# Four stored copies of the rows of B and C, each read by 32 partitions

### Which function is being tuned?

```python
x_dbl = xi @ x_proj_w
delta, Bm, Cm = jnp.split(x_dbl, [DT_RANK, DT_RANK + D_STATE], axis=-1)
delta = softplus(delta @ dt_proj_w + dt_proj_b)
deltaA = exp(delta[..., None] * A)
deltaB_u = delta[..., None] * Bm[:, :, None, :] * xi[..., None]
def step(state, inputs):
    dA_t, dBu_t, C_t = inputs
    state = dA_t * state + dBu_t
    return state, einsum('bdn,bn->bd', state, C_t)
```

### Which lines change?

The scratch holds the 32 rows of a chunk four times. SyncE starts four stores instead of one and waits for all of them. Each read takes the source of partitions 0 to 31 from the first copy, of 32 to 63 from the second, and so on. Sizes, pieces and the order of the reads stay.

```diff
+COPIES = 4
...
-    bc_scratch = nc.dram_tensor("bc_scratch", (CHUNKS, BC, SEQ), F32, kind="Internal").ap()
+    bc_scratch = nc.dram_tensor("bc_scratch", (CHUNKS, COPIES, BC, SEQ), F32, kind="Internal").ap()
...
+            def spread(dst, q, lo, hi):
+
+                src = bc_scratch[q, :, lo:hi].unsqueeze(1).broadcast_to([COPIES, P // COPIES, hi - lo, SEQ])
+                return sp.dma_start(dst, src)
+
             for q in range(CHUNKS):
                 sp.wait_ge(bc_rows_ready, q + 1)
-                sp.dma_start(bc_scratch[q], bc_rows[RANK:XP, :]).then_inc(bc_stored, 16)
-                sp.wait_ge(bc_stored, 16 * (q + 1))
+                for c in range(COPIES):
+                    sp.dma_start(bc_scratch[q, c], bc_rows[RANK:XP, :]).then_inc(bc_stored, 16)
+                sp.wait_ge(bc_stored, 16 * COPIES * (q + 1))
                 for i, (lo, hi) in enumerate(BC_PIECES):
                     before = (q - 1) * UNITS + hi // 2
                     if q:
                         sp.wait_ge(dBu_ready, before)
-                    sp.dma_start(b_all[:, lo:hi, :], bc_scratch[q, lo:hi].partition_broadcast(P)).then_inc(b_in[i], 16)
+                    spread(b_all[:, lo:hi, :], q, lo, hi).then_inc(b_in[i], 16)
                     if q:
                         sp.wait_ge(prod_ready, before)
-                    sp.dma_start(c_all[:, lo:hi, :],
-                                 bc_scratch[q, NST + lo:NST + hi].partition_broadcast(P)).then_inc(c_in[i], 16)
+                    spread(c_all[:, lo:hi, :], q, NST + lo, NST + hi).then_inc(c_in[i], 16)
...
-                        act.wait_ge(bc_stored, 16 * n)
+                        act.wait_ge(bc_stored, 16 * COPIES * n)
```

### What did one profiled run look like?

How to read it: one execution, slowest core, us unless ns; L and a number is a source line. 1 busy time by engine, 2 the same in 40 slices (tenths; PEclk the granted TensorE clock), 3 DMA queues, 4 the chain that set the end, 5 groups by cost and what they waited for, 6 DMA issues and landing times.

```text
span 182.1 us, 3245 instructions; the slowest of 8 cores (179.8 to 182.1 us)
## 1 busy us (share of the span) xinstructions
PE 170.0 (93%) x1172; PEld 147.1 (81%) x1172; DVE 115.2 (63%) x245; ACT 108.6 (60%) x190; POOL 53.6 (29%) x38
## 2 busy tenths in 40 slices
PE   6977999998999989899999889999999999999994
PEld 6976999897989979777554778976957589999993
DVE  1329367444016799869999969998989666322112
ACT  2257343328999998998748957599771202433330
POOL 1436550002000027625677011566465410000000
PEclk9999999999999999999999999999999999999999
DMA  2899860000002799400005899300000000000000
GB/s 66 199 296 312 208 144 2 4 0 4 2 7 44 126 189 376 193 0 4 0 7 87 93 176 430 139 2 0 5 0 2 0 0 4 29 0 4 0 0 29
DMA packets 11167, 14.48 MB, mean 80 GB/s; under 512 B 2320, under 2 KB 7824, under 8 KB 10640
## 3 DMA queue, kind: packets, MB, share of 16 engines
q1 hardware_dynamic: 11152, 14.28, 29.9%
HBM read 13.95 MB, written 0.33 MB: 78 GB/s over the span
## 4 chain that ended last, share of the span: by engine, by line
PE 59%; ACT 11%; issue 9%; DVE 7%; DMA 5%; POOL 5%; DVEq 1%; SPq 1%; POOLq 0%; ACTq 0%
PE oP L754 23%; PE yb L721 10%; PE hP L740 7%; PE hP L742 6%; PE hP L741 6%; DMA x_all<-in_L_attn_x 5%; PE front L673 4%; POOL prod L316 4%; ACT L326 4%; ACT dA L420 3%; ACT hT L345 3%; PE yb L718 1%; POOL rstd L307 1%; DVE convw_sb L537 1%; DVE x_all L604 1%
## 5 line engine op out<-in xcount | busy, mean ns | idle before, releaser
L754 PE MATMUL oP<-w_sb,hT 128*128 128x128 f32 x512 | 66.5, 277 | 3.3 <-DVE x_all L604 2.8
L754 PEld LDWEIGHTS oP<-w_sb,hT 128*128 128x128 f32 x512 | 62.3, 192 | 7.7 <-issue 6.5
L345 ACT ACTIVATE hT<-hP 128x512 f32<-128x512 f32 x64 | 37.6, 597 | 44.0 <-PE hP L742 39.2
L316 POOL TENSOR_TENSOR prod<-state,c_all 128x1024 f32<-128x1024 f32 x16 | 37.9, 2367 | 51.9 <-DVE dBu L614 51.8
L604 DVE SCALAR_TENSOR_TENSOR x_all<-oP,combine_w,x_all 128x128 f32<-128x128 f32 x64 | 21.7, 347 | 40.2 <-PE oP L754 39.7
L740 PE MATMUL hP<-lnT_hi,w_hi 128*128 128x256 f32 x128 | 41.4, 323 | 2.6 <-ACT hT L345 1.3
L623 DVE TENSOR_TENSOR_SCAN state<-dA,dBu 128x1024 f32<-128x1024 f32 x16 | 36.5, 2282 | 0.3
L742 PE MATMUL hP<-lnT_hi,w_lo 128*128 128x256 f32 x128 | 36.0, 282 | 0.0
L741 PE MATMUL hP<-lnT_lo,w_hi 128*128 128x256 f32 x128 | 36.0, 281 | 0.0
L721 PE MATMUL yb<-prod,ident 128*128 128x512 f32 x64 | 30.2, 596 | 0.2 <-POOL prod L316 0.2
L326 ACT ACT_TABLE_LOAD x22 | 28.2, 1283 | 1.3 <-PEq L770 0.7
(11 more groups left out here) (76 smaller groups left out, 96.1 us busy)
## 6 DMA issues: line engine op xcount, KB each, us to landing
dA<-in_L_ffn_w SPq DMA_DIRECT2D x8, 256.0 KB, 6.8
w_sb<-in_L_ffn_w SPq DMA_DIRECT2D x8, 256.0 KB, 7.0
b_all<-bc_scratch SPq DMA_DIRECT2D x2, 1024.0 KB, 15.0
c_all<-bc_scratch SPq DMA_DIRECT2D x2, 1024.0 KB, 14.0
b_all<-bc_scratch SPq DMA_DIRECT2D x4, 256.0 KB, 8.4
c_all<-bc_scratch SPq DMA_DIRECT2D x4, 256.0 KB, 11.6
b_all<-bc_scratch SPq DMA_DIRECT2D x2, 512.0 KB, 14.3
c_all<-bc_scratch SPq DMA_DIRECT2D x2, 512.0 KB, 13.2
```

Of the source, the lines that this page charges most:

```text
L316: pool.tensor_tensor(prod[:, u % NPROD], state[:, u % NSTATE], c_all[:, 2 * k:2 * k + 2].unsqueeze(2).broadcast_to([P, 2, HALVES, SEQ]), A ...
L345: act.activation(hT[:, i % HT_BUFS, a * HK:(a + 1) * HK], hP[:, a], ACT.Gelu).then_inc(gelu_done, 1)
L754: ins = pe.matmul(oP[:, t, 0:C], hT[:, i % HT_BUFS, k, t * P:(t + 1) * P], w2_sb[:, e, k, :], start=k == 0, stop=k == KF - 1)
```

### How long did it take before?

| what | value |
|---|---|
| time, median of 3 runs | 183.29 us (183.14 to 183.36) |
| time of the profiled execution | 183.89 us |
| its span, core 7 (slowest; all cores 179.8 to 182.1) | 182.1 us |
| busy share PE, DVE, ACT, POOL | 93%, 63%, 60%, 29% |
| chain that ended last | PE 59%, ACT 11%, issue 9%, DVE 7%, DMA 5%, POOL 5% |
| DMA: moved, mean rate | 14.48 MB, 80 GB/s |
| store of the rows (`bc_scratch<-bc_rows`), issue to landing | 1.5 us, 32 KB |
| reads of 256, 512, 1024 KB of B, median issue to landing | 8.4, 14.3, 15.0 us |
| the same of C | 11.6, 13.2, 14.0 us |
| VectorE's wait for the reads of B: core 7, core 5 | none, 0.7 us |

### What was predicted before the run?

The prediction took compute in a fixed order, not the reads, to bound the kernel. Reads starting 1.2 us later but 1 us or more quicker cancel within the slack, giving 183.3 us, between 182.8 and 184.4.

### Did it help?

The edit cost 17.9% of the run time.

The changed kernel takes 215.56 us (median of 5 runs, 215.16 to 217.97) against 183.33 us for the kernel before in the same comparison: a ratio of 1.179, with a 95% interval from 1.175 to 1.184, or 32.2 us more. The profiled execution's span is 216.2 us on its slowest core, core 1. The spans of the eight cores run from 203.6 to 216.2 us, so every core lost at least 20 us.

What follows compares the result with a forecast made beforehand.

Steps and rivals of the forecast that it cites:

- the time of the reads: Reads of B and C from the scratch: predicted 1 us or more quicker, cancelling a start 1.2 us later.
- its other side: Reads no faster, piece 2 of B 1.2 us later, dBu for pair 2 slips 1.1 us: 184.4 us; slower, chance 0.32.
- two of them arrive with only 0.33 and 0.08 us to spare: First chunk, slowest core: B's pieces 0 and 2 land 0.33 and 0.08 us before VectorE makes dBu from them.
- the first read starts 1.2 us later: SyncE's queue: three added stores per chunk at about 0.4 us each delay the first read to about 54.9 us.
- the slack: First chunk: spare time between landing and first use of B's pieces, 0.33 us for piece 0, 0.08 for piece 2.
- the bad case: First chunk: reads get no faster, dBu for pair 2 slips 1.1 us and the scans carry it to 184.4 us.
- the narrow source: Source all 128 partitions read at once, thought to limit small pieces to 154 GB/s against 429; four copies widen it fourfold.
- the small pieces: Small pieces of the reads, fetched at 154 GB/s with all DMA engines busy, against 429 for the larger pieces.
- The first piece of B: Piece 0 of B, first chunk, needed for dBu of pair 0: has to land in 5.6 us instead of 6.5.
- the third pair of states: Pair 2, first chunk: its dBu needs B's piece 2, 0.08 us to spare; slips 1.1 us if reads get no faster.
- faster data gives nothing back: VectorE runs in a fixed order, so data arriving faster than it can take saves no time.
- The way to the other side that I named: Reads no faster, dBu for pair 2 slips 1.1 us, the scans carry it to 184.4 us; slower, chance 0.32.

### Why was the prediction wrong?

The main cause of the outcome, 215.56 us against 183.33, is that each read of B and C ran on 4 of the 16 DMA engines. The new source is written as 4 copies x 32 partitions, and the way the repetition is written decides how many engines take part. The engines' busy share during the reads fell from about 1.0 to 0.25, the number of packets under way at once from 16 to 4, the rate from between 154 and 429 GB/s to between 84 and 103, and the last piece of C landed 40 us after its issue instead of 14. Two kernels show this from both sides. With one copy and one store, and only the repetition written as 4 x 32, the kernel took 213.62 us (the kernel before: 184.58 on that chip). With the four copies kept and the dimensions turned round to 32 x 4 it took 186.41. With eight copies written as 8 x 16 the share was 0.51 and the time 191.34: the number of engines goes with the leading dimension, 4, 8, and all 16 for 32. The second dimension went the other way, 32, 16 and 4, so these runs alone do not tell which of the two sets the number.

This is a rule of the Trainium skill, on the page "DMA: Bandwidth & Descriptors": in "Rules for kernel authors" it says that an outermost dimension of size c below 16, "e.g. a leading zero-stride broadcast of c copies", confines the whole transfer to at most c engines, and in "Why a DMA increments its semaphore by 16 and not by 1" that the number is the largest one up to 16 that divides the slowest dimension of both sides. By that, 4 against 128 partitions gives 4, 8 gives 8 and 32 gives 16; the shares measured, 0.25 to 0.26, 0.50 to 0.52 and 0.90 to 1.05, agree.

Point by point:

- The step that failed is the time of the reads. The forecast of 183.3 us took them to become 1 us or more quicker, and its other side, 184.4 us, took them to get no faster; that they could become slower stands nowhere. Behind both lay, without a word, that the reads keep all engines. I read the diff as where the bytes come from and how many stores there are, and did not look at the form of the source. The last read of a chunk took 40 us instead of 14, which is worth some 29 of the 32 us (215.56 us in all, 186.41 on another chip with the dimensions turned round).
- That nothing on the slowest core waits for the reads, and that two of them arrive with only 0.33 and 0.08 us to spare, was right, and it is why there was no cushion: in the changed kernel VectorE waited 23.5 us for B and GpSimd 14.8 us for C on the slowest core.
- That the first read starts 1.2 us later was nearly right: it started 1.4 us later. What that costs was undersized: I took it to vanish in the slack, and put it at 1.1 us for the bad case. With four stores and the old reads the kernel took 186.53 us against 184.58, 1.95 us more. In the profiled execution of that kernel, whose span is 2.2 us longer, 1.45 us are the late start reaching VectorE through the third pair of states; the other 0.7 us arose ahead of the stores, and their cause is open.
- That the narrow source is what limits the small pieces, and that four copies widen it, is not borne out. With all engines at work, four copies gave 186.41 us and one copy 186.53. The first piece of B, which I wanted in 5.6 us, took 6.8 with four copies read as 32 x 4, against 6.5 before. I had seen one core only: at 154 GB/s while the small pieces went out, at 429 later. The last section shows what its neighbour was doing.
- That faster data gives nothing back, as VectorE's order is fixed, was not put to the test, since no run made the data arrive earlier on the whole.

So even with the engines kept busy the change loses 1%: the stores delay the reads, and the copies buy nothing that could be measured. The way to the other side that I named (the reads no faster, the third pair of states late, 184.4 us) was the mechanism of that remainder, at about half its size.

TensorE's busy time rose from 170.0 to 180.3 us with the same instructions. Part of its work was done at the lower clock: after standing still from 75 to 80 us it was granted 0.50 from 80 to 85 us. It stood still in a stretch in which VectorE was waiting for B. What the lower clock adds to the end was not separated.

### What carries over to other kernels?

When a diff changes the form of a transfer, read its outermost dimension on both sides before its bytes: in this kernel a leading 4 left 12 DMA engines idle and cost 29 us, and the same data with 32 in front did not. In these profiles the sign was a DMA share that stayed near 4/16 or 8/16 while transfers were queued; the low rate at a share of 1.0 (154 GB/s) in the kernel before was something else. A read that nobody waits for may still be only a tenth of a microsecond from being waited for, as one was here (0.08 us); so compare its landing with its first use before adding work ahead of it.

### What did the hardware show that was not expected?

The low rate of the small pieces goes with what the neighbouring core is doing, and not with the number of copies of the source. In the kernel before, the windows of cores 6 and 7 over the same 4 us, and core 7 some microseconds later:

```profile
core 6: us, PE busy (x) PEld busy (x) DVE busy (x) ACT busy (x) POOL busy (x), PEclk, DMA share, GB/s
62.00:66.00 4.00, 4.00 (x35) 3.90 (x33) 3.02 (x3) 4.00 (x11) 0.00 (x0) 1.00 1.05 436
70.00:74.00 4.00, 3.73 (x33) 3.55 (x32) 3.96 (x5) 3.95 (x7) 2.38 (x1) 1.00 0.02 8
...
core 7: us, PE busy (x) PEld busy (x) DVE busy (x) ACT busy (x) POOL busy (x), PEclk, DMA share, GB/s
...
70.00:74.00 4.00, 3.72 (x33) 3.54 (x32) 3.97 (x5) 3.83 (x8) 2.38 (x1) 1.00 0.89 354
```

While core 6 reads at 436 GB/s, core 7 gets 154 (from 62 to 66 us); when core 6 is done (8 GB/s), core 7 gets 354. The other pairs go the same way in those 4 us: 401 and 223 on cores 0 and 1, 425 and 133 on 2 and 3, 407 and 166 on 4 and 5. One core of each pair is ahead, and the other makes do with 31 to 56% of its rate, its engines shown as busy all the while. Core 7 moves larger pieces later, but the size of the pieces does not explain its low rate: core 6's packets of 2 KB took 92 ns each in the mean from 58 to 62 us, while core 7's of the same size took 265 from 62 to 66 us. With four copies and the source written as 32 x 4, three pairs are as uneven (152 and 375 GB/s on cores 0 and 1) and one is nearly even (255 and 205 on 6 and 7). That the neighbour is the cause is argued from these rows; no run kept one core of a pair still, and what decides which core goes first was not tried.

The Trainium skill's "HBM Reference", section "Specifications (TRN2)", puts a core alone at about 425 GB/s and each of two that stream at once at about 358. The faster core, at 436, comes near the first figure though its neighbour was reading too; the two did not get about 358 each but 436 and 154, 590 together.

An engine of the four did about as much as one of sixteen: 84 to 103 GB/s over 4 is 21 to 26 GB/s each, and 429 over 16 is 27. Fewer engines did not work faster one by one.
